# The second layer's offset moved into the residual, its copy-out moved to ScalarE

**Profiler page.** One profiled execution on the slowest core, in us unless ns is written; L12 is line 12 of the kernel. 1 busy time (PEld: TensorE's weight loads), 2 busy tenths in 40 slices (PEclk: granted clock), 3 DMA queues, 4 the chain that ended last, 5 costly groups with the idle time before them and its releaser, 6 DMA issues.

```text
span 2182.2 us, 29382 instructions
## 1 busy us (share of the span) xinstructions
PE 1937.0 (89%) x9542; PEld 1344.2 (62%) x9542; DVE 2093.1 (96%) x2703; ACT 1545.9 (71%) x2413; POOL 1847.9 (85%) x1516
## 2 busy tenths in 40 slices
PE   7779898998989899898998989899898998989787
PEld 5346575765657566575665657566575765657566
DVE  4899999999999999999999999999999999999994
ACT  5666877768677676777768677776877768676643
POOL 4687988988989798997989989898988989989882
PEclk8889999999989999899999999999998999989999
DMA  4211212222121221212222121221211222121210
GB/s 157 63 59 44 82 57 61 72 70 84 58 74 54 82 73 64 80 60 61 69 73 83 57 74 55 82 75 63 80 60 61 69 73 84 56 76 45 78 58 20
DMA packets 103896, 149.86 MB, mean 69 GB/s; under 512 B 10936, under 2 KB 53568, under 8 KB 103616
## 3 DMA queue, kind: packets, MB, share of 16 engines
q1 hardware_dynamic: 103744, 147.99, 21.6%
HBM read 138.78 MB, written 9.18 MB: 68 GB/s over the span
## 4 chain that ended last, share of the span: by engine, by line
DVE 45%; PE 25%; issue 15%; ACT 7%; POOL 6%; DVEq 0%; DMA 0%; POOLq 0%; ACTq 0%; SPq 0%
DVE hrows L669 25%; DVE y L681 15%; PE hT L390 5%; PE moe_ps L645 5%; PE side_ps L502 4%; POOL bu L1111 4%; PE moe_ps L624 3%; DVE pre_ps L745 2%; PE side_ps L521 2%; PE pre_ps L453 2%; ACT dA_ps L878 1%; ACT hid L1097 1%; PE pre_ps L442 1%; DVE xres L863 1%; ACT xs L954 1%
## 5 line engine op out<-in xcount | busy, mean ns | idle before, releaser
L1111 POOL TENSOR_TENSOR bu<-xs,bbc 128x1024 f32<-128x1024 f32 x512 | 1220.5, 2391 | 40.2 <-DVE hrows L669 34.9
L878 ACT ACTIVATE dA_ps<-dt,alog_s 128x512 f32<-128x512 f32 x992 | 673.3, 686 | 458.8 <-DVE hrows L669 455.0
L390 PE MATMUL hT<-ident,hrows 128*128 128x128 f32 x4096 | 623.9, 286 | 164.4 <-DVE y L681 159.8
L390 PEld LDWEIGHTS hT<-ident,hrows 128*128 128x128 f32 x4096 | 496.6, 147 | 432.0 <-DVE y L681 183.5
L681 DVE SCALAR_TENSOR_TENSOR y<-hT,cT,y 128x512 f32<-128x512 f32 x960 | 698.4, 728 | 26.8 <-PE hT L390 25.2
L669 DVE TENSOR_TENSOR_SCAN hrows<-dA_ps,carry,bu 128x512 f32<-128x512 f32 x496 | 629.3, 1273 | 1.7 <-POOL bu L1111 1.6
L669 DVE TENSOR_TENSOR_SCAN hrows<-dA_ps,bu 128x512 f32<-128x512 f32 x496 | 599.2, 1213 | 3.4 <-ACT dA_ps L878 3.0
L624 PE MATMUL moe_ps<-xnT,m1w 128*128 128x512 f32 x512 | 250.2, 611 | 6.8 <-ACT hid L1083 4.2
L645 PE MATMUL moe_ps<-m2w,hid 128*128 128x256 f32 x1024 | 239.4, 379 | 0.0
L645 PEld LDWEIGHTS moe_ps<-m2w,hid 128*128 128x128 f32 x1024 | 190.8, 190 | 23.9
L1294 POOL TENSOR_TENSOR hid<-hid,grow 128x512 f32<-128x512 f32 x128 | 169.5, 1330 | 0.2 <-DMA grow<-g_rows 0.2
(11 more groups left out here) (211 smaller groups left out, 2449.4 us busy)
## 6 DMA issues: line engine op xcount, KB each, us to landing
bbc<-b_rows SPq DMA_DIRECT2D x256, 256.0 KB, 3.2
grow<-g_rows SPq DMA_DIRECT2D x128, 256.0 KB, 3.4
m1w<-in_m SPq DMA_DIRECT2D x128, 128.0 KB, 2.0
xn<-in_x SPq DMA_DIRECT2D x16, 512.0 KB, 5.0
xres<-in_x SPq DMA_DIRECT2D x16, 512.0 KB, 5.4
out_y<-hres SPq DMA_DIRECT2D x15, 512.0 KB, 3.2
win_s<-in_win SPq DMA_DIRECT2D x1, 1024.0 KB
f_s<-in_f SPq DMA_DIRECT2D x2, 512.0 KB, 5.0
```

The source lines that it names most:

```text
L390: t = pe.transpose(hT[i % NHT][:, g * P:(g + 1) * P], hrows[:, (q * G + g) % NH, j * P:(j + 1) * P], ident[:, :])
L878: act.activation(dA_tile(s), dt[c % 2][:, g, :], ACT.Exp, scale=nega[:, g, n:n + 1]).then_inc(s_dA, 1)
L1111: pool.tensor_tensor(bu[i % NBU][:, :, :], xs[c % 2][:, 2 * half:2 * half + 2, :], bbc[q % NBB][:, :].unsqueeze(1).to_broadcast([P, 2, T]) ...
```

**Timings so far.**

- time, median of 3: 2186.29 us (2186.09 to 2187.61)
- the profiled execution's own time: 2184.03 us
- its span in the profile: 2182.2 us
- VectorE (DVE) busy: 2093.1 us, 96%
- TensorE (PE) busy: 1937.0 us, 89%
- GpSimd (POOL) busy: 1847.9 us, 85%
- ScalarE (ACT) busy: 1545.9 us, 71%
- mean granted TensorE clock: 0.948 of full speed

**Reference program.**

```python
h = _mamba(x, ...)
h = _ln(h + x, ln1_w, ln1_b)
f = jnp.einsum('bld,ed->ble', h, ffn_w1) + ffn_b1
f = jnp.where(f >= 0, f, SLOPE * f)
f = jnp.einsum('ble,de->bld', f, ffn_w2) + ffn_b2
return _ln(f + h, ln2_w, ln2_b)
```

**Modification.** The normalised residual now carries the second layer's offset: the column offset of the first norm becomes ln1_b + ffn_b2, and since the first layer reads the same tile, its own offset is corrected once, on the chip, to ffn_b1 - ffn_w1 ffn_b2 (8 products with one column, two small VectorE instructions). In 15 chunks the copy from side_ps to SBUF is done by ScalarE, at the same slots 47 and 52, with no addition; in the tail VectorE copies.

```diff
-        fb2_s = sb("fb2_s", [P, DM])
+        fb2_s = sb("fb2_s", [P, K])
...
+            def setup():                                   # TensorE
+                yield 20
+                w.wait_ge(s_wrest, N_WREST)
+                w.wait_ge(s_yin, J)
+                for m in range(F):
+                    for k in range(K):
+                        t = pe.matmul(side_ps[:, m:m + 1], f1_s[:, k, m * P:(m + 1) * P], fb2_s[:, k:k + 1],
+                                      start=(k == 0), stop=(k == K - 1))
+                t.then_inc(s_fbmm, 1)
...
             def attn(c):                                   # TensorE, before the gate product
+                    w.wait_ge(s_fbc, 1)
...
+                yield 22                                   # VectorE, set-up
+                w.wait_ge(s_fbmm, 1)
+                dve.tensor_tensor(fb1_s[:, :], fb1_s[:, :], side_ps[:, 0:F], ALU.subtract).then_inc(s_fbc, 1)
+                w.wait_ge(s_wrest, N_WREST)
+                dve.tensor_tensor(ln1_col[:, 1, :], ln1_col[:, 1, :], fb2_s[:, :], ALU.add).then_inc(s_fbc, 1)
...
                 yield from stats(2 * c, (at + 25, at + 26, at + 27))      # VectorE, attn(c)
-                for r in range(2):
-                    yield at + (47, 52)[r]
-                    w.wait_ge(s_f2mm, 2 * c + r + 1)
-                    w.wait_ge(s_h1tr, K * (c + 1))
-                    w.wait_ge(s_hn, 2 * c + 1)
-                    w.wait_ge(s_wrest, N_WREST)
-                    dve.tensor_tensor(h1[:, 2 * r:2 * r + 2, :], side_ps[:, :].rearrange("p (j d) -> p j d", j=2),
-                                      fb2_s[:, :].unsqueeze(1).to_broadcast([P, 2, DM]), ALU.add).then_inc(s_hres, 1)
                 yield from stats(2 * c + 1, (at + 52, at + 52, at + 53))
...
-                    w.wait_ge(s_wrest, N_WREST)            # ScalarE, attn(c), before h1T is written
+                    w.wait_ge(s_fbc, 2)
...
+                for r in range(2):                         # ScalarE, attn(c), after the first layer
+                    yield at + (47, 52)[r]
+                    w.wait_ge(s_f2mm, 2 * c + r + 1)
+                    w.wait_ge(s_h1tr, K * (c + 1))
+                    w.wait_ge(s_hn, 2 * c + 1)
+                    act.activation(h1[:, 2 * r:2 * r + 2, :], side_ps[:, :].rearrange("p (j d) -> p j d", j=2),
+                                   ACT.Copy).then_inc(s_hres, 1)
```

More of the change, by code:

```diff
@@ L160, in build_block @@
         N_MS = 5
+        s_fbmm, s_fbc = sem("fbmm"), sem("fbc")
         s_bu, s_dA, s_scan, s_carry, s_hT, s_sum, s_term, s_added = (
@@ L648, in moe @@
                         t.then_inc(s_m2mm, 1)
-            weave(FIRST, [Stream(tail())] + [Stream(f(c)) for c in range(NC) for f in (attn, moe, pre)], main)
+            weave(FIRST, [Stream(setup()), Stream(tail())] + [Stream(f(c)) for c in range(NC) for f in (attn, moe, pre)], main)
         @block.vector
@@ L829, in tail @@
                     w.wait_ge(s_ln, r + 1)
-                    dve.tensor_tensor(h1[:, 2 * r:2 * r + 2, :], half_bank(r)[:, :].rearrange("p (j d) -> p j d", j=2),
-                                      fb2_s[:, :].unsqueeze(1).to_broadcast([P, 2, DM]), ALU.add).then_inc(s_lres, 1)
+                    dve.tensor_copy(h1[:, 2 * r:2 * r + 2, :], half_bank(r)[:, :].rearrange("p (j d) -> p j d", j=2)
+                                    ).then_inc(s_lres, 1)
                     half_stats(2 + r)
                     w.wait_ge(s_ln, r + 3)
+                    w.wait_ge(s_wrest, N_WREST)
                     dve.tensor_tensor(h1[:, 2 * r:2 * r + 2, :], h1[:, 2 * r:2 * r + 2, :],
@@ L1327 @@
         "wout": rows(a[A + "out_proj_w"].T),
-        "fb2": every(a[A + "ffn_b2"])[:, 0, :],
+        "fb2": rows(a[A + "ffn_b2"]),
         "ln1_rows": np.stack([rows(a[A + "ln1_w"]), rows(a[A + "ln1_b"])], 1),
```

**After the run.** New time over old: 1.0054, so slower.

| | before | after |
|---|---|---|
| time, median | 2186.19 us (2185.60 to 2187.61) | 2198.07 us (2197.43 to 2198.48) |
| the profiled execution's own time | 2184.03 us | 2198.35 us |
| its span in the profile | 2182.2 us | 2196.6 us |
| VectorE busy | 2093.1 us | 2079.3 us |
| ScalarE busy | 1545.9 us | 1559.3 us |

The change makes the kernel slower: the ratio is 1.0054, with a 95% interval of 1.0042 to 1.0066. VectorE is busy for 13.8 us less, and the span is 14.4 us longer, so VectorE waits 28.2 us more. The profiled execution of the kernel before is 2.2 us under its median and that of the kernel after close to its own, so the difference of the profiles, 14.4 us, is above that of the medians, 11.9 us.

A forecast was written before the change was run, and what follows sets the result against it. The prediction took VectorE to bound the kernel, busy for 2093.1 of 2182.2 us. 15 chunks at +0.7 us, about +10 us, plus about 1 us of set-up, gave 2197 us, between 2178 and 2208.

The forecast's parts named there:

- The first addition fills a gap: First addition of each chunk on VectorE: the scan behind it waits for ScalarE's exponential, so removal starts it only 0.1 to 0.2 us earlier.
- The copy ends 1.5 us later than the addition did: First copy, behind three exponentials on ScalarE, ends near 1326.1 us; TensorE's third second-layer projection block starts 1.5 us later.
- The transposes behind that block move by 1.5 us: hT transposes on TensorE move from 1327.86 to 1329.4 us; the accumulation that ran at 1329.34 starts about 0.6 us later.
- Taking away the second addition gives back 0.68 us: Second addition of each chunk: its removal gives VectorE 0.68 us back.
- The gate product, which needs the bank that the second copy empties, starts 1.1 us later: Second copy ends near 1335.4 us; gate product starts some 1.1 us later, expert products and transposes pass on about 0.8 us.
- 0.7 us per chunk, 10 us in all: Net loss over the 15 chunks with two copies each: +0.7 us per chunk, about +10 us.
- About 1 us for the set-up: One-time set-up of the corrected offsets adds about 1 us.
- The way to the other side: TensorE catches up before its transposes are wanted; VectorE keeps about 0.8 us per chunk: 2174 us; faster by over 0.2%: 0.15.

**Why the prediction held, and where a term was off.**

**The main cause.** The first of the two copies of each chunk stands on ScalarE behind three exponentials that are late, so TensorE gets the bank that the copy empties back 1.5 us later than before, and stands idle 1.20 us, in the chunk looked at. TensorE issues its transposes of the scan's states behind the block of products that needs the bank, so they are late too, and VectorE, which bounds the kernel, waits for them: 46.3 us in all instead of 25.2 us. Moving only this copy ahead of two of the three exponentials, with all else of the change in place, brought the time from 2198.07 us to 2183.45 us. With only the second copy on ScalarE the time was 2186.39 us, with only the first 2201.67 us, and 2186.38 us in the kernel before. That shows the first copy's place as the cause. In the last chunk, where the exponentials aren't late, TensorE did not wait for the copy.

The Trainium skill, "PSUM — Partial Sum Buffer", section "Engine vs sequencer instructions", says that ScalarE's queue is strictly first in, first out and that matmuls start in program order. The trace agrees at both places: the copy, whose input was complete, started at 1333.92 us behind the exponentials, and the transposes, which needed nothing of it, started only after the block that did (1334.55 us, then 1337.72 us).

Point by point:

- *The first addition fills a gap: without it the scan behind it starts only 0.1 to 0.2 us earlier.* Right, at its lower end. It starts 0.09 us earlier and waits 0.42 us for its exponential. Over the kernel these waits grew from 3.0 to 10.2 us. They are not the loss: they are as long, 10.4 us, in the kernel of 2183.45 us, whose first copy stands ahead of two of the exponentials.
- *The copy ends 1.5 us later than the addition did, and TensorE's next block of the second layer starts 1.5 us later.* Right: the copy took 0.57 us and ended 1.52 us later, and the block's first weight load started 1.47 us later and its first matmul 1.36 us, each measured from the same scan.
- *The transposes behind that block move by 1.5 us and the accumulation that needs them by 0.6 us.* Right: 1.46 us and 0.62 us.
- *Taking away the second addition gives back 0.68 us.* Slightly too much: it gave back 0.58 us in this chunk. An instruction of VectorE that waits for nothing begins 0.08 us before the one ahead of it has ended, so an addition of 0.68 us occupies about 0.60 us of VectorE's time (from 1323.89 to the next start at 1324.49 us). By that, the 30 additions were worth an estimated 18.0 us of VectorE's time and not 20.4 us. Busy time fell only by 13.8 us. An estimate of the rest: the waits for transposes and exponentials came 58 times more often (82 and 17 against 38 and 3), and each one ends an overlap of 0.08 us, which makes 4.6 us.
- *The gate product, which needs the bank that the second copy empties, starts 1.1 us later, and 0.8 us of it are passed on.* It started 0.82 us later, since the second copy ended about 0.2 us earlier than estimated; and all 0.82 us were passed on, as VectorE stood that much later at its addition of the experts' output.
- *0.7 us per chunk, 10 us in all.* Somewhat too small. The time rose by 11.9 us by the medians, 0.79 us for each of the 15 chunks; the two profiles give 0.89 us, or 13.4 us, but that of the kernel before is 2.2 us under its median. The prediction took 0.7 us although its own working for the one chunk came to about 0.8 us, and 0.82 us were measured there.
- *About 1 us for the set-up.* Not seen, and not excluded. The kernel with both copies on VectorE, which has the set-up, took 2186.17 us against 2186.38 us, within 2 us either way. If the set-up cost nothing, this term made up for part of the one before it, and it was luck that the sum of 2197 us came within 1.1 us of 2198.07 us.
- *The way to the other side: if TensorE catches up, 2174 us,* which lay outside the range given. It did not come about: TensorE did not catch up. The nearest case is the kernel with the first copy ahead of two of the exponentials, where TensorE is hardly held up: there, all 30 additions are off VectorE and the gain is 2.9 us (0.9 to 5.0 by the 95% interval), not 12 us. A reason is seen with only the second copy on ScalarE: VectorE gained 0.53 us at the statistics, TensorE's gate product was no earlier, and the next accumulation waited it away.

**What to carry to other kernels.**

When an instruction moves to a less busy engine, ask not only how long it takes there but what stands ahead of it in that engine's order and who waits for its result: here two copies of 0.58 us on an engine busy for 71% cost 0.79 us per chunk, since three late exponentials stood ahead of it and the transposes for the bounding engine stood behind its waiter. The same copy two slots earlier turned a loss of 12 us into a gain of 3 us. And time taken from the busiest engine is gained only if the next thing it waits for also comes earlier. Here one addition filled a wait, and what followed the other was tied to TensorE's chain: with the first copy out of TensorE's way, both together were worth 2.9 us of 2186 us.

**What the runs showed of the hardware that was not expected.**

- A copy of 128 x 512 fp32 values from PSUM to SBUF took 580 ns on ScalarE, against 681 ns for the copy and 680 ns for the addition on VectorE. The Trainium skill, "VectorE: DVE Perf Modes", section "Specifications", places ScalarE closer to PSUM and VectorE closer to SBUF; the durations agree with that order, though no run tells the place from the engine.
- VectorE's busy time fell by 13.8 us where 30 instructions of 0.68 us, 20.4 us, were removed; instructions that follow each other without a wait overlap by 0.08 us, so busy times of instructions don't add up to time saved.
- One short fall of TensorE's granted clock accounts for most of the 2.0 us between the profiles of two kernels that take the same time by their medians. The four matmuls of a gate product took 3.46 us in one, with a granted clock of 0.50 from 2115.70 to 2118.30 us, and 1.98 us at 1.00 in the other, and VectorE waited 1.67 us for the transposes behind them. Executions of the kernel before range over 3.6 us (2184.18 to 2187.80 us), so a difference of 2 us between two single profiles need not come from the edit.
- VectorE is 95% busy or more in all these kernels, and its share does not rank them: 2079.3 us busy at 2198.07 us, 2077.3 us at 2183.45 us, 2085.9 us at 2186.39 us, 2093.5 us at 2186.17 us.
